# A gather loop on GpSimd that waits only for the readers of its row buffer

### What does this kernel compute?

```python
def _L1_gnn_ref(x, edge_index, edge_attr, ...):
    src, dst = (ei[0], ei[1])                       # edges, and one loop per node
    e = relu(ea @ ee_w1 + ee_b1) @ ee_w2 + ee_b2
    msg = x[src] + e
    agg = jax.ops.segment_sum(msg, dst, num_segments=n)
    h = (1.0 + eps) * x + agg
    h = relu(_ln(h @ w1 + b1, g1, be1))             # 256 -> 1024
    h = relu(_ln(h @ w2 + b2, g2, be2))             # 1024 -> 1024
    y = h @ w3 + b3                                 # 1024 -> 256
    return relu(_ln(x + y, bn_g, bn_b))

x = _layernorm(x + _L0_gnn_ref(x, src, dst, edge_weight, ...))
x = _layernorm(x + _L1_gnn_ref(x, src, dst, edge_attr_64, ...))
```

### Which lines change?

Two waits of the gathers of blocks 3 to 24 are dropped. Tiles from 4 on waited for all sums of the block in front (`sum_done` at 10p), and tiles from 13 on also for the transposed h of the block in front (`h_turned` at p). Each tile keeps the wait for the sums that read its own row buffer (`row_free`). By that rule tiles 0 to 3 wait for 10(p-1) + 2, tiles 4 to 7 for 10(p-1) + 4 (in place of 10p), tiles 8 to 15 for 10p in effect, since nothing is told between step 3 and step 9, and tile 16 for 10p + 2.

```diff
-            FEW_AHEAD, MORE_AHEAD = 4, 13
...
                 def row_gather(path, p, b, j):
 
                     free = path.row_free(p, j // 2)
-                    if WINDOWS < p < BLOCKS and j >= FEW_AHEAD:
-                        free = max(free, SUMS * p)
                     if free > 0:
                         pool.wait_ge(sum_done, free)
-                        pool.nop(nofuse=True)
-                    if WINDOWS < p < BLOCKS and j >= MORE_AHEAD:
-                        pool.wait_ge(h_turned, p)
                         pool.nop(nofuse=True)
                     pool.indirect_dma_start(
                         out=grow[:, j, :].bitcast(F32), out_offset=None, in_=table_dram,
```

### Where does the old version spend its time?

The page is one execution under the profiler, slowest core; times in us unless marked ns, Lnnn a source line. Parts: engine busy times, 40 slices in busy tenths (PEclk is TensorE's granted clock), DMA queues, the critical chain, the costliest instruction groups (busy, mean ns, idle before and its releaser), DMA issues.

```text
span 1131.9 us, 21235 instructions
## 1 busy us (share of the span) xinstructions
PE 1079.9 (95%) x5297; PEld 893.0 (79%) x5297; DVE 987.4 (87%) x2795; ACT 687.3 (61%) x1677; POOL 802.4 (71%) x840
## 2 busy tenths in 40 slices
PE   6899999999999999999899999999999999999996
PEld 4788777777777777777677888888888888888875
DVE  6999999999999999999987888888888888888865
ACT  4577777787777777667644455445545554554453
POOL 7777777777777777777677777777777777777610
PEclk9999999999999999999999999999999999999998
DMA  8457767767766656667877777777777777777620
GB/s 236 139 157 203 204 191 204 207 189 204 207 192 185 180 169 178 189 176 206 279 210 218 209 218 212 218 220 219 209 217 224 211 213 222 222 210 216 204 74 12
DMA packets 106088, 222.13 MB, mean 196 GB/s; under 512 B 20003, under 2 KB 57369, under 8 KB 106010
## 3 DMA queue, kind: packets, MB, share of 16 engines
q0 software_dynamic: 53408, 164.16, 50.8%
q1 hardware_dynamic: 52602, 57.11, 16.1%
HBM read 203.96 MB, written 17.23 MB: 195 GB/s over the span
## 4 chain that ended last, share of the span: by engine, by line
PE 65%; DVE 12%; POOL 9%; issue 8%; DMA 4%; ACT 1%; POOLq 0%; DVEq 0%; ACTq 0%
PE ps_z L1405 28%; POOL raw L990 8%; PE ps_e L1128 7%; PE ps_s L1349 6%; PE ps_y L1405 6%; PE ps_sum L1133 4%; PE ps_sum L1135 4%; DVE msg L2182 4%; PE ps_tr L1474 3%; DVE msg L2188 3%; DVE oh L225 3%; DMA raw<-in_x,src_all 3%; PE ps_w L1228 2%; PE ps_y L1354 1%; POOL grow L1051 1%
## 5 line engine op out<-in xcount | busy, mean ns | idle before, releaser
L1051 POOL DMA_INDIRECT grow<-table_dram,src_all x401 | 389.0, 970 | 144.1 <-issue 118.2
L990 POOL DMA_INDIRECT raw<-in_x,src_all x399 | 378.6, 949 | 121.5 <-issue 102.7
L1405 PE MATMUL ps_z<-w_high,a 128*128 128x512 f32 x784 | 252.4, 393 | 0.5 <-DVE a L2545 0.5
L1128 PE MATMUL ps_e<-we,attr 65*128 65x256 f32 x832 | 225.0, 392 | 14.4 <-DVE msg L2188 12.8
L1133 PE MATMUL ps_sum<-msg,oh 128*128 128x512 f32 x464 | 227.6, 491 | 7.4 <-DVE msg L2188 6.6
L1677 ACT ACTIVATE msg<-raw,w_sb 128x256 fp32r<-128x256 f32 x416 | 193.5, 499 | 53.9 <-DMA raw<-in_x,src_all 45.9
L225 DVE TENSOR_SCALAR oh<-lane,rel 128x128 fp32r<-128x128 f32 x871 | 211.6, 302 | 16.7 <-DMA raw<-in_x,src_all 16.6
L1128 PEld LDWEIGHTS ps_e<-we,attr 65*128 65x128 f32 x832 | 152.8, 193 | 57.3 <-issue 34.3
L2182 DVE SCALAR_TENSOR_TENSOR msg<-raw,w_sb,msg 128x256 fp32r<-128x256 f32 x416 | 182.0, 474 | 8.7 <-ACT msg L1680 8.3
L1135 PE MATMUL ps_sum<-msg,oh 128*128 128x512 f32 x464 | 184.0, 397 | 0.0
L1908 ACT ACTIVATE aF<-ps_tr,be,g 128x128 f32<-128x128 f32 x392 | 149.6, 464 | 37.9 <-PE ps_tr L1474 35.7
(11 more groups left out here) (189 smaller groups left out, 1559.5 us busy)
## 6 DMA issues: line engine op xcount, KB each, us to landing
attr<-in_attrT SPq DMA_DIRECT2D x50, 192.0 KB, 4.0
raw<-in_x,src_all POOLq DMA_INDIRECT x416, 3.1
grow<-table_dram,src_all POOLq DMA_INDIRECT x401, 3.8
w_raw<-in_m_w SPq DMA_DIRECT2D x48, 128.0 KB, 3.7
table_dram<-table SPq DMA_DIRECT2D x23, 256.0 KB, 2.8
attr<-in_attrT SPq DMA_DIRECT2D x24, 160.0 KB, 4.2
xs<-in_x SPq DMA_DIRECT2D x24, 128.0 KB
xTb<-in_xT SPq DMA_DIRECT2D x24, 128.0 KB, 2.6
```

Of the source, the lines that this page charges most:

```text
L990: pool.indirect_dma_start(out=raw[:, j, :], out_offset=None, in_=x, in_offset=bass.IndirectOffsetOnAxis(ap=src_all[:, q * TILES + j:q * TI ...
L1051: pool.indirect_dma_start(out=grow[:, j, :].bitcast(F32), out_offset=None, in_=table_dram, in_offset=bass.IndirectOffsetOnAxis(ap=src_all[ ...
L1128: mm = pe.matmul(ps_e[k % 3][:, (j - j0) * D:(j - j0 + 1) * D], attr[:, j * P:(j + 1) * P], we1[:, :], start=True, stop=True)
L1405: mm = pe.matmul(acc, left[a], right[b], start=False, stop=stop and a == 1, skip_group_check=True)
```

### How fast was the old version?

| | before |
|---|---|
| median of 3 runs | 1132.28 us |
| the profiled execution's own time | 1133.75 us |
| its span in the profile | 1131.9 us |
| TensorE busy, whole span | 1079.9 us (95%) |
| VectorE, ScalarE, GpSimd busy | 987.4, 687.3, 802.4 us |
| gathers of the second stage (L1051) | 389.0 us busy in 401, 970 ns each |
| from a gather's issue to its landing, median | 3.8 us |
| granted clock of TensorE, whole span | 0.994 |

### What was expected?

The prediction took TensorE to bound the kernel. It summed 0 us in the steady part, about 0.3 us gained at the loop's start and nothing at the end to about 1132.0 us, range 1130.0 to 1135.0 us.

### Faster or slower?

New time over old: 0.9972, so close to no change.

The changed kernel took 1130.85 us (median of 13 runs, 1128.67 to 1134.17) against 1134.16 us for the kernel before in 13 runs (1132.07 to 1136.16; its first three are those with the median of 1132.28): a ratio of 0.9972, with a 95% interval of 0.9963 to 0.9981, or 3.2 us less (2.1 to 4.2). Timed again on another occasion it took 1130.86 us against 1134.37 us, a ratio of 0.9974 (0.9964 to 0.9984). The profiled execution of after has a span of 1130.2 us, 1.7 us less than the one before.

The account below looks back on a forecast made before the run.

Parts of the forecast that it names:

- TensorE sets the pace of the steady part: Between 800 and 900 us TensorE is busy for all 100.00 us, GpSimd for 73.86; the change gains 0 us there.
- The idle time moves from tile 4 to tile 16, and the gain doesn't pile up: Steady iterations: tiles 4 to 15 come about 1 us earlier, tile 16 only 0.16 us; the period stays TensorE's.
- The wait for the turned h: Gathers of tiles 13 to 15: this wait does not seem to bind, as they run on at their usual spacing.
- A part of the 1.6 us of waits for rows, say 0.3 us: Start of the loop, 600 to 700 us: TensorE loses 1.2 + 0.4 us waiting for gathered rows; about 0.3 us is gained.
- Nothing at the end: End of the loop: the change gains nothing there.
- The sum: Whole kernel: 0 us in the steady part, 0.3 us at the loop's start, nothing at the end, giving about 1132.0 us.
- within 0.3%: Whole kernel: a time within 0.3% of the kernel before, chance 0.80; faster by more 0.06, slower by more 0.14.
- The rival, a stretched VectorE chain: Moved gathers stretch a VectorE chain TensorE waits for, 0.2 us in some 22 iterations: 1136.7 us; slower by over 0.3%: 0.14.

### Why was the prediction right or wrong?

**The main cause.** The kernel is about 3 us faster (ratio 0.9972, interval 0.9963 to 0.9981), and by the traces 1.7 us of that are the last block of gathers, block 24. There, in the kernel before, GpSimd stood 3.62 us before tile 4: first for the sums, to 1059.79 us, then for a standstill of its own of 2.91 us. The gathers behind were 2.2 us later than in the changed kernel, and TensorE waited 1.45 us, to 1082.69 us, for the rows of tile 16. Without the wait GpSimd goes through the same standstill while two gathers are still being done, and TensorE waits for no row there; its last iteration, from one transpose of h to the next, takes 19.76 us in place of 21.45 us. With only the one wait of tile 4 of block 24 dropped, the iteration took 19.77 us; with the waits put back in that block alone, 21.47 us.

**TensorE sets the pace of the steady part: right.** It was forecast that nothing is gained there, and from 643 us to 1068 us the iterations take 22.40 us in every trace, with and without the waits.

**The idle time moves from tile 4 to tile 16, and the gain doesn't pile up: right.** In the iteration near 810 us tile 4 starts 1.0 us earlier against TensorE (forecast: about 1 us) and tile 16, ahead of which GpSimd now idles 0.81 us, 0.15 us earlier (forecast: 0.16 us). The wait for the turned h did not bind in the steady part, as forecast.

**"A part of the 1.6 us of waits for rows, say 0.3 us", at the start of the loop: not settled.** In both traces of the changed kernel the whole wait is gone. But there TensorE had run for some microseconds at 1.2 GHz near 587 us, before the gathers were due, and so came later to the same rows. The kernel with the waits put back for block 24 alone, whose blocks 3 and 4 run free, still has 1.4 us of such waits from 607 us on, against 1.6 us before. Tile 4 of block 3 is held 0.2 us less, and iterations with like clock differ by 0 to 0.4 us there. That allows the 0.3 us and does not show it.

**"Nothing at the end": the step that failed.** The last block gave 1.7 us. The step stood on waits of TensorE read from 600 to 1080 us, and the third wait for gathered rows, 1.4 us, comes at 1082 us. The whole-span list of the same view would have given it: 2.7 us in three waits where the part to 1080 us held 1.2 us in two. And the price of a dropped wait was taken from one steady iteration, 0.56 us beyond the usual 0.30; in one block of 22 it was 3.3 us, as the standstill stands behind it.

**The sum.** The forecast gain was 0.3 us and the measured one 3.2 us (2.1 to 4.2). The time, 1130.85 us, lies within the forecast 1130.0 to 1135.0 us, but that is luck: it is owed to the width of the range and to the kernel before itself, whose median was 1132.28 us in three runs and 1134.16 us in thirteen. Taken off the 1132.28 us from which the forecast started, 3.2 us would have given 1129.1 us, below the range. Likewise "within 0.3%", given 0.80, came out by a hair: the gain is 0.28%, and its interval (0.19 to 0.37%) reaches beyond.

**The rival, a stretched VectorE chain: not seen.** VectorE is busy for less, 82.76 against 83.69 us between 800 and 900 us, and no iteration of the steady part got longer.

**What stays open.** About 1 us of the gain. With the waits back for block 24 alone the ratio was 0.9992 (0.9982 to 1.0002), and at equal clock (a line through all runs, 0.64 us for each 0.001 of mean granted clock) 0.9 us (+- 0.6) remained, against 0 to 0.4 us that the traces show outside the last block. It may be scatter. The times alone do not show the last block's part either: with the waits dropped for block 24 only, the ratio was 0.9995 (0.9987 to 1.0004), though TensorE's last iteration took 19.76 us; only at equal clock is that kernel 1.6 us (+- 0.6) faster.

Nor is it shown what the standstill is: that it takes part in the delay is read from the records, and no run moved it by itself. By an estimate from the trace before it had to take part: without it tile 4 would have started 0.77 us behind the sums, at 1060.53 us, 2.37 us earlier. The gather of tile 16 would then have landed at 1082.55 - 2.37 = 1080.18 us, and TensorE wanted its rows at 1082.69 - 1.45 = 1081.24 us. The gather behind it, the last, landed at 1083.20 us and would have done so at 1080.83 us, also before that.

### What carries over to other kernels?

A wait that costs half a microsecond in a steady loop can cost several in the one place where something else stands right behind it; so look at every instance of the wait for its longest idle time, not at a typical one, and read the waits of the bounding engine to the very end of the span. A queue of gathers that is let run a few items ahead hides such hiccups, and here one gather more that may pass was enough. Where the engine that bounds is busy all the time, don't expect more from it than that. A standstill that comes at a fixed count of issued gathers can be found ahead by counting: here it was due at tile 4 of the last block.

### What did the runs show of the hardware?

GpSimd's stream of gathers stands still for 2.91 us four times in the second stage, in all eight traces: at tile 2 of block 7, tile 14 of block 12, tile 9 of block 18 and tile 4 of block 24. Counted in the order of issue, by the waits for the sums that the stream passes (one for each gather), these are exactly 97 gathers apart, each time and in every trace. In the kernel before the standstills end at 676.6, 803.5, 931.0 and 1062.7 us, and in the changed kernel at 676.8, 797.4, 929.1 and 1060.2 us, so it is not the time that sets them. Nor is it a wait in the program or the number of instructions: with the waits for the turned h, 119 to 121 waits of all kinds lie from one to the next, and in the changed kernel 97. It goes by the number of gathers issued; why is open. The one in block 7 shows in the timeline of before as a small idle time, at tile 2, since gathers were queued:

```profile
676.84 0.94 POOL L1051 DMA_INDIRECT grow<-table_dram,src_all  x1 [0.76 <-PE ps_s L1349]
```

The stream runs ahead of the engine: in the changed kernel the wait of tile 4 was passed at 1057.30 us, and the gather of tile 3 started at 1058.52 us. The Trainium skill, "Advanced Engine Details and Errata", section "Engine Queue Depths", gives GpSimd a queue of 8 instructions. The trace agrees that there is one; no run here shows its depth.

A gather's row in the profile ends well before its data are there: 0.95 us busy, 3.8 us from issue to landing. The Trainium skill, "Perfetto Trace Analysis", section "DMA Instruction — SWDGE (GPSIMD)", says that the profiled end is that of making the descriptors (the entries that tell the DMA engines what to move), not that of the transfer; these two numbers agree that it is not the landing.

TensorE's clock fell to its lower level, 1.2 GHz, for stretches of 3.4 to 6.8 us around the start of the second stage's loop (546 to 614 us), but not in each execution and not always at the same place: two of the eight traces have no such stretch. Busy times (TensorE's first, behind the length) and clock of four-microsecond windows, in the kernel before and then in the second trace of the changed kernel:

```profile
604.00:608.00 4.00, 3.16 (x13) 1.98 (x11) 2.72 (x8) 3.43 (x10) 3.08 (x4) 1.00 0.76 214
608.00:612.00 4.00, 3.24 (x18) 3.03 (x19) 1.76 (x4) 1.50 (x4) 3.09 (x4) 0.77 0.74 202
612.00:616.00 4.00, 4.00 (x24) 3.82 (x24) 1.47 (x6) 2.47 (x7) 3.04 (x4) 0.80 0.69 195
```

```profile
580.00:584.00 4.00, 3.10 (x18) 2.21 (x16) 2.75 (x11) 3.40 (x10) 3.09 (x4) 1.00 0.70 204
584.00:588.00 4.00, 2.88 (x14) 2.70 (x15) 3.90 (x8) 4.00 (x13) 3.09 (x4) 0.68 0.73 211
588.00:592.00 4.00, 4.00 (x27) 3.73 (x26) 1.68 (x4) 1.16 (x3) 3.09 (x4) 0.90 0.75 209
```

Both times TensorE had been partly idle just before: it was busy for 3.16 of 4 us and for 3.10 of 4 us. The two cost differently. With the stretch behind the waits for rows near 608 us, 14.61 us pass from the start of the gather of tile 0 of block 4 to the transpose of h behind it in the kernel before (605.74 to 620.35 us), and 12.8 us in the kernel whose wait for all sums begins at tile 5, and whose clock stayed up. Of these 1.8 us, 0.6 are the waits for rows themselves (1.6 against 1.0 us), which leaves some 1.2 us for the clock. With the stretch near 587 us, the first three iterations took 72.33 us together in the second trace of the changed kernel, against 72.18 us in the kernel with the wait from tile 5: it costs little there, and the waits for rows twenty microseconds later are gone with it. Which stretches an execution gets is thus worth as much as a good part of what the change gains, and enters the 2.6 to 6.1 us by which single runs of one kernel differ.
